# A row of ones filled by GpSimd instead of VectorE, and later weights loaded behind a wait, in a two-layer attention kernel

### What is the reference?

```python
g = x.reshape(1, 16, 16, 32, 6)
xn = ((g - mean(g)) / sqrt(var(g) + 1e-5)).reshape(x.shape)      # per group of 6 channels
q, k, v = split_heads(xn @ W + b)                                # 12 heads of 16
attn = softmax(scale * q @ k.T + rel_h[..., :, None] + rel_w[..., None, :])
x = x + (attn @ v) @ Wo + bo                                     # twice, with other weights
```

### What was edited?

The row of ones is filled by POOL, after the low-rank copy and before the first `split_maxima`, and counts on a semaphore of its own, `made_bias_row`, which POOL waits for itself and which the output product waits for instead of the second count of `made_ones`. DVE's `pick_zeros` has three fills instead of four. SP waits for the three transfers of `win[0]` before it issues `lora_ab` and everything after it: nine issues in all.

```diff
@@ semaphores
+        made_bias_row = sem("made_bias_row")
@@ SP
                 sp.dma_start(win[l][CH:CH + 1, 0, :], w_in[C:C + 1, :]).then_inc(ld_win[l], 16)
                 if l == 0:
+                    sp.wait_ge(ld_win[0], 48)
                     sp.dma_start(lora_ab[:, :, :], lora).then_inc(ld_lora, 16)
@@ POOL
             pool.tensor_copy(lora_rows[0:RANK, :, :], lora_ab[:, :, :]).then_inc(lora_sb, 1)
             pool.wait_ge(lora_sb, 1)
+            pool.memset(ont[C - P:C - P + 1, 1, :], 1.0).then_inc(made_bias_row, 1)
+            pool.wait_ge(made_bias_row, 1)
@@ DVE, pick_zeros
-                dve.memset(ont[C - P:C - P + 1, 1, :], 1.0).then_inc(made_ones, 1)
@@ PE, before the output products
                 pe.wait_ge(ld_wout[l], 48)
-                pe.wait_ge(made_ones, 2)
+                pe.wait_ge(made_bias_row, 1)
```

### Where does the old version spend its time?

How to read it: one execution, slowest core, us unless ns; L and a number is a source line. 1 busy time by engine, 2 the same in 40 slices (tenths; PEclk the granted TensorE clock), 3 DMA queues, 4 the chain that set the end, 5 groups by cost and what they waited for, 6 DMA issues and landing times.

```text
span 70.6 us, 1570 instructions
## 1 busy us (share of the span) xinstructions
PE 62.8 (89%) x574; PEld 51.5 (73%) x574; DVE 48.5 (69%) x110; ACT 49.2 (70%) x92; POOL 26.6 (38%) x61
## 2 busy tenths in 40 slices
PE   4996989999998999899997899999988998989950
PEld 4995869999767776655786769999766896555640
DVE  3789498999999993414258578999999886224420
ACT  2973194789999999992421096679999999993410
POOL 4846899998033135999405000000023132000000
PEclk9999999999999999999999999999999999999996
DMA  0789600000000000000000000000000000000003
GB/s 0 178 248 238 164 0 9 0 0 0 5 0 0 0 0 9 5 0 0 0 0 0 14 0 0 0 0 0 0 0 0 9 0 0 0 0 0 0 0 111
DMA packets 1575, 1.75 MB, mean 25 GB/s; under 512 B 344, under 2 KB 1178, under 8 KB 1568
## 3 DMA queue, kind: packets, MB, share of 16 engines
q1 hardware_dynamic: 1280, 1.49, 8.1%
q10 hardware_dynamic: 288, 0.16, 0.8%
HBM read 1.46 MB, written 0.20 MB: 23 GB/s over the span
## 4 chain that ended last, share of the span: by engine, by line
PE 56%; ACT 24%; DVE 12%; issue 4%
ACT pt L383 12%; PE ps L813 11%; ACT qs L336 10%; PE ps L681 5%; PE ps L728 5%; PE ps L596 4%; PE ps L794 4%; DVE zq L564 4%; PE ps L650 3%; PE ps L667 3%; PE ps L784 3%; PE ps L766 3%; PE ps L636 3%; PE ps L769 2%; PE ps L745 2%
## 5 line engine op out<-in xcount | busy, mean ns | idle before, releaser
L336 ACT ACTIVATE qs<-ps 64x512 fp32r<-64x512 f32 (+1 forms) x30 | 17.7, 590 | 0.8
L481 DVE TENSOR_REDUCE nm<-ps 128x2 f32<-128x512 f32 x24 | 15.5, 687 | 1.2 <-PE ps L681 0.8
L316 POOL CAST nmhl<-nm 128x4 fp32r<-128x4 f32 x12 | 2.3, 189 | 25.3 <-DVE nm L481 25.3
L681 PE MATMUL ps<-ks,qs 128*128 128x256 f32 x48 | 10.4, 305 | 0.9 <-DVE nm L481 0.3
L383 ACT ACTIVATE pt<-ps 128x1024 f32<-128x1024 f32 x10 | 10.3, 1027 | 0.2
L709 PE MATMUL ps<-qs,ks 128*128 128x256 f32 x48 | 9.4, 298 | 0.9 <-ACT qs L336 0.9
L681 PEld LDWEIGHTS ps<-ks,qs 128*128 128x128 f32 x48 | 7.1, 188 | 2.9 <-issue 2.6
L709 PEld LDWEIGHTS ps<-qs,ks 128*128 128x128 f32 x48 | 6.8, 189 | 1.7 <-issue 1.6
L794 PE MATMUL ps<-xn,win 97*128 97x256 f32 (+1 forms) x24 | 5.7, 385 | 1.3 <-DVE xn L542 1.3
L336 ACT ACTIVATE zq<-ps 64x256 fp32r<-64x256 f32 x6 | 2.3, 380 | 5.8 <-PE ps L794 5.7
L336 ACT ACTIVATE rr_hi<-ps 64x384 fp32r<-64x384 f32 x8 | 3.9, 485 | 3.3 <-PE ps L813 3.1
(11 more groups left out here) (105 smaller groups left out, 124.1 us busy)
## 6 DMA issues: line engine op xcount, KB each, us to landing
win<-in_w_in_dram SPq DMA_DIRECT2D x4, 216.0 KB
xt<-in_x_dram SPq DMA_DIRECT2D x2, 96.0 KB, 2.3
wout<-in_w_out_dram SPq DMA_DIRECT2D x2, 96.0 KB
wout<-in_w_out_dram SPq DMA_DIRECT2D x2, 48.0 KB
out_dram<-res ACTq DMA_DIRECT2D x1, 96.0 KB, 1.7
out_dram<-res SPq DMA_DIRECT2D x1, 96.0 KB, 1.7
rel_raw<-in_rel_dram ACTq DMA_DIRECT2D x1, 62.0 KB, 2.5
win<-in_w_in_dram SPq DMA_DIRECT2D x2, 2.2 KB
```

The source lines that it names most:

```text
L336: return act.activation(dst, src, ACT.Copy, scale=scale)
L481: dve.tensor_reduce(nm[:, p, a, :], ps[:, S_BANK[a], :].rearrange("p (t k) -> p t k", k=T), AX.X, ALU.max, negate=True).then_inc(max_sb, 1)
L681: last = mm(ps[:, S_BANK[a], t * T:(t + 1) * T], qs[:, 2 * p + a, t * P:(t + 1) * P], ks[:, 2 * p + a, :], start=True, stop=True)
```

### What were the times without the change?

| what | value |
|---|---|
| runs | 75.06, 72.73 and 72.13 us, median 72.73 |
| profiled execution | 72.31 us |
| its span, first to last instruction | 70.6 us |
| mean granted TensorE clock | 0.992 |
| PE busy | 62.8 us, 89% of the span |
| DVE, ACT, POOL busy | 48.5, 49.2 and 26.6 us |
| chain that ended last, by engine | PE 56%, ACT 24%, DVE 12%, issue 4% |
| transfers | 1.46 MB read, 0.20 MB written |

### What happened to the run time?

Change in run time: -0.94%.

| | before | changed |
|---|---|---|
| runs, median (lowest to highest) | 72.70 us (72.08 to 75.06, 17) | 71.91 us (71.59 to 72.55, 17) |
| ratio to before, 95% interval | | 0.9906 (0.9878 to 0.9934) |
| profiled execution, its span | 72.31, 70.6 us | 71.99, 70.2 us |

Ratios here leave out executions more than 1.5% above the fastest of the same kernel.

What follows compares the result with a forecast made beforehand. The prediction took the chain through DVE's row of ones, first normalisation and PE's first projection as the bound. Mean of three times 72.39, less 0.33 for the fill and 0 for the rest, gave 72.1 us; range 71.6 to 72.8.

Steps and rivals of the forecast that it cites:

- The fill leaves DVE: Layer 0's first normalisation on DVE starts 0.30 to 0.38 us earlier, taken as 0.33, passing through both layers to the end.
- The sign of being wrong: The whole time: forecast counts as wrong if it falls by more than 0.5 us, or if it rises.
- PE has finished its matmuls on zeros by then: PE before the first projection: zeros are done, so it follows 0.14 behind the normalised half, at about 6.58.
- The fill joins POOL: After POOL's low-rank copy: some 0.3 us plus 0.05 of wait, covered by 2.10 us of idle time; effect 0.
- The wait on SP: Nine issues held on SP until the first input weights land, at 5.1 to 5.5; costs 0 and gains 0.
- equal lag of 0.14 in both layers: PE starts 0.14 us after the first normalised half in both layers, so layer 0's weights were there already.
- The second rival: First projection: the first input weights become the next wait, so 72.1 to 72.4 us; chance 0.10.
- The rule of the shared port: DVE's normalisation and POOL's second power lock each other out by the Trainium skill; sum about 72.3 instead of 71.98 us.
- The first rival: DVE's first normalisation waits for POOL's second power anyway, so nothing is gained: 72.3 or 72.4 us; chance 0.12.
- The refill: An instruction refill queues behind the held loads, late by up to 2.3 to 2.5 us: 74.5 us; chance 0.05.

Runs made afterwards that it cites:

- Before with 8: Kernel before the change with 8 instead of 18 matmuls on zeros before the first projection; ratio 1.0043 (1.0007 to 1.008).
- changed with 8: Changed kernel with 8 instead of 18 matmuls on zeros before the first projection; ratio 0.9907 for five of ten executions, the others at 73.36 to 80.32 us.
- the fill alone: Kernel before with the row of ones moved to POOL but no wait on SP; ratio 0.9935 (0.9908 to 0.9962), median 72.01 us.
- the marker: One-element copy on ACT that waits for layer 0's input weights, added to the changed kernel without its SP wait; that wait ended at 6.28.
- wait on SP only: Kernel before with SP's wait for the first input weights added and the fill left on VectorE; ratio 0.999 (0.996 to 1.002).
- changed, again: Changed kernel run once more without edit, on one chip with the two halves of the change; ratio 0.9938 (0.9904 to 0.9972).
- fill alone, again: Row of ones moved to POOL, no wait on SP, against the kernel before, repeated on another chip; ratio 0.9951 (0.9921 to 0.9981).

### Why was the prediction right, step by step?

**The fill leaves DVE: the right place, too small a price.** Forecast 5.98 to 6.06 for the normalised half, taken 6.03; measured 5.97. With that the term is 0.39, not 0.33, just over its upper end of 0.38. It passed to the end whole, as forecast, and the two halves of the change, run apart, show that it is the fill's. Two things in the step were wrong all the same.

I had the normalisation held by DVE's own queue once the fill was gone. It is held by POOL's first power: in seven of the ten profiles without the fill on DVE, the first half ends 1.11 to 1.12 after the start of that power, whether the last fill before it starts at 5.49 or at 5.91, or has been moved away. That 5.97 came so near to 6.03 is luck.

And 0.38 is not the upper end. In the other three of the ten, the second half's mean and variance come late, behind slow group sums, and DVE is the last to be ready. The two kernels with 8 zeros are such a pair, with the other fills at the same time in both. Before with 8, the chain; changed with 8, DVE's timeline:

```profile
6.13 0.14 DVE pick_rl L460
6.28 0.11 issue
6.39 0.27 DVE ont L461
...
6.69 0.42 DVE xn L542
7.11 0.14 issue
7.25 1.55 PE ps L794 x6
```

```profile
6.11 0.17 DVE L464 MEMSET pick_rl<- 128x132 f32 x1
6.20 0.27 DVE L545 TENSOR_SCALAR xn<-xt,mv,rstd 96x256 f32<-96x256 f32 x1
```

The first half ends at 6.47 instead of 7.11, and PE starts at 6.62 instead of 7.25: **0.63 earlier**. More than the fill's own 0.27 goes: the gap of 0.11 before it goes too, the normalisation starts before the span of the last fill has ended, and it takes 0.27 instead of 0.42. Why it is shorter, no run shows. In the first profile of the changed kernel only 0.39 of this came back, with POOL's power the next to hold the step.

**The sign of being wrong came up.** I had written that a fall of more than 0.5 us is out of reach of these edits. The first comparison has 0.68 by the ratio (0.48 to 0.89) and 0.79 by the medians; the other two have 0.45 and 0.34 by the ratios, 0.57 and 0.62 by the medians. The step that was too small is the one above. That the forecast is only 0.2 off is partly luck: I started from 72.39, 0.31 below the median of the kernel before (72.70), and took off 0.33 where the medians fell by 0.79, and the two errors nearly cancel.

**"PE has finished its matmuls on zeros by then": not always.** In the fill alone they end at 7.36 and in the changed kernel's second profile at 7.05, behind the normalised half (6.47 in both).

**The fill joins POOL: right.** 0.30 for about 0.3, 1.57 us of cover left where 2.10 - 0.35 = 1.75 was expected.

**The wait on SP: right in its worth, as far as the ratios tell, wrong in its landing.** I put the landing at 5.1 to 5.5 from the bytes moved and from the fall of the rate at 5.0. Both told when the bytes went out, not when the wait on them could end. In the changed kernel the engines moved nothing from 5.5 to 6.0, and SP's first held issue still came at 5.79; without the wait the marker stood at 6.28. The reading "equal lag of 0.14 in both layers" was the sound one. Without the wait the margin before PE's need was 0.24 in that profile, not the 1 us or more that my landing gave. The second rival, with the weights as the next wait, is refuted for the typical execution: the fill alone, in its second profile, starts the projection at 6.52 like the changed kernel.

**The rule of the shared port: the row decided.** The normalisation ran inside POOL's power in every profile with the fill gone. In the fill alone it ran from 6.20 for 0.27, and POOL's second power ran from 6.06 to 6.61. Neither waited for the other, and the longer 0.41 was also taken with POOL idle (fill alone, second half, 6.64 to 7.05). So the full block that the Trainium skill (SBUF — State Buffer, Who interferes with whom) describes is not seen for this pair; whether this instruction enters a two-port mode at all, no row here tells. The first rival is refuted.

**The refill: refuted.** The loads end by 11.5, where 11 to 12 was expected, and the chain after has PE without a pause from 9.88 to 14.66:

```profile
9.88 1.11 PE ps L816 x16
11.00 0.32 PE ps L653 x2
11.32 0.90 PE ps L816 x16
12.22 0.33 PE ps L639 x2
12.54 0.90 PE ps L816 x16
13.44 0.32 PE ps L639 x2
13.76 0.90 PE ps L816 x16
14.66 0.02 issue
```

**Not foreseen: how the gain varies.** The time follows the start of the first projection almost alone, and that start depends on PE's pace. Time less that start, in the profiles of all versions, with starts from 6.19 to 7.63, is 65.35 to 65.49:

| profile | 18 zeros take | projection starts | time |
|---|---|---|---|
| before | 1.17 | 6.91 | 72.31 |
| wait on SP only | 1.18 | 7.22 | 72.59 |
| changed | 1.17 | 6.52 | 71.99 |
| changed, again | 1.62 | 6.89 | 72.35 |
| fill alone | 1.93 | 7.20 | 72.56 |
| fill alone, again | 1.17 | 6.52 | 71.89 |

Where PE's pace rises late, the zeros end at up to 7.36, and the fill's removal gains nothing: 7.20 against 6.91 to 7.25 with the fill. Where only the group sums are slow and the zeros are no hindrance, it gains 0.63. That the mix of such executions is why one comparison gave 0.68 us and another 0.34 is argued from this table, not shown: most runs have no profile.

### What carries over to other kernels?

A fill of constants costs its whole length and its gaps where it stands in the queue before an instruction that the chain goes through, however small its share of the engine's time: here 0.39 to 0.63 us for a fill of 0.27. Look at what is queued between a result and the step that everything waits for. Before taking out a second such piece, work out when the other conditions of that step are met: here POOL's power holds the step to 5.97, and the fills that are left would let it go at 5.90. And the last byte of a load is not its landing: bound the landing by a waiting instruction, not by the byte count.

### What did the runs show of the hardware that I had not expected?

The wait for the first input weights ended later than their transfer seemed to. With nothing queued behind them it ended at 5.54 to 6.07 in seven profiles; in the earliest of these the engines moved 5 GB/s from 5.00 to 5.50 and nothing from 5.50 to 6.00. With other loads queued behind them it ended at 6.28 in the one profile that marks it, and by 6.19 in another. That the loads behind them cause the difference is argued, not shown.

PE's matmuls on zeros ran at two paces. The 28 at the start take 3.17 / 28 = 0.113 each; the 18 later ones take 0.065 or 0.107 (1.17 and 1.93 over 18), or between the two (1.62 in all, in one profile). The granted clock reads 1.00, 2.4 GHz, in all these stretches, so the column doesn't show what changed. The Trainium skill (TensorE: Matmul & The Clock Gate, What you observe) tells of matmuls back to back whose pace nearly doubles in the course of a run, at a moment that varies from run to run; the two paces and their varying moment agree with that, by a factor of 1.65 to 1.74 here.

The same normalisation of 96 x 256 took 0.27 to 0.30 us in four profiles, for the first half, and 0.38 to 0.41 in the others. Where POOL's first power holds it, it ends at the same distance from that power whether it takes 0.30, 0.38 or 0.41, so part of a longer one may be waiting. Why was not tried.
